# Attention output of four heads at a time, and softmax sums added off TensorE

### What is the reference?

```python
def _L0_xattn_ref(x, context, mask, Wq, Wkv, Wo, bo):
    q = x @ Wq
    k, v = jnp.split(context @ Wkv, 2, axis=-1)
    q, k, v = (heads(q), heads(k), heads(v))          # H, DH = 16, 64
    sim = jnp.einsum('bhid,bhjd->bhij', q, k) * SCALE
    sim = jnp.where(mask[:, None, None, :], sim, max_neg)
    sim = jnp.clip(sim, -5.0, 5.0)
    attn = jax.nn.softmax(sim, axis=-1)
    out = jnp.einsum('bhij,bhjd->bhid', attn, v)
    return out.transpose(0, 2, 1, 3).reshape(...) @ Wo + bo
...
x = x + jnp.tanh(g_xattn[0]) * _L0_xattn_ref(_layernorm(x), ctx, mask, Wq, Wkv, Wo, bo)
x = x + jnp.tanh(g_ffn[0]) * _L0_ffn_ref(_layernorm(x), gate_W, gate_b, wi_W, wi_b, wo_W, wo_b, lora_A, lora_B)
# _L0_ffn_ref: top1 = argmax(x @ gate_W.T + gate_b); per token the expert i = top1:
#   relu(x @ wi.T + wi_b + (x @ A_i.T) @ B_i.T) @ wo.T + wo_b
```

### Which lines change?

The step "apply" now does a unit of four heads: the 32 rows of PSUM of each block belong to one head, and the two halves of a head's 64 columns stand side by side in one bank (o_ps). The exponentials of the two key blocks of a pair are added in SBUF by a new step "sum", on VectorE for six pairs and on GpSimd for ten, and one product with ones per head takes that sum to a bank of its own (den_ps). So there is one set of these banks where there were two, and the exponentials have four slots where they had two. The step "norm" runs once per unit, without the add of the key blocks' sums. The rows of Wo are laid out for the new order. All five lists of steps are new; among other moves the remainders of wv, of both contexts, of one half of wo, of the gate and of two more pieces of wq and wk change from GpSimd to VectorE. `first` equals `b == 0` here, since WHOLE_STEPS is empty. The lists of ScalarE and of the DMA queue, also new, are left out below.

```diff
--- before.py
+++ after.py
@@ -3,42 +3,41 @@
 from contextlib import ExitStack
 
 TENSOR_ORDER = (
-    "fill 0.6, xT 0.0, q 0.0, k 0.0, q 0.1, scores 0.0, scores 0.1, k 0.1, v 0.0, v 0.1, k 0.2, v 0.2, "
-    "apply 0.0, scores 0.2, scores 0.3, v 0.3, q 0.2, apply 0.1, k 0.3, xT 1.0, apply 0.2, scores 0.4, "
-    "scores 0.5, q 0.3, apply 0.3, v 1.0, k 1.0, apply 0.4, scores 0.6, scores 0.7, v 1.1, apply 0.5, q 1.0, "
-    "apply 0.6, k 1.1, scores 1.0, scores 1.1, q 1.1, apply 0.7, q 1.2, v 1.2, scores 1.2, scores 1.3, "
-    "apply 1.0, v 1.3, apply 1.1, wo 0.0, k 1.2, wo 0.1, scores 1.4, scores 1.5, apply 1.2, q 1.3, apply 1.3, "
-    "k 1.3, x2T 0.0, apply 1.4, scores 1.6, gate 0.0, scores 1.7, apply 1.5, downT 0.0, up 0.0, add_lora 0.0, "
-    "up 0.1, add_lora 0.1, apply 1.6, up 0.2, add_lora 0.2, apply 1.7, wo 1.0, wo 1.1, wo_end 1.0, wo_end 1.1, "
-    "up 0.3, add_lora 0.3, y 0.0, x2T 1.0, y 0.1, gate 1.0, up 1.0, up 1.1, downT 1.0, up 1.2, add_lora 1.0, "
-    "add_lora 1.1, add_lora 1.2, up 1.3, add_lora 1.3, y 1.0, y_end 1.0, y 1.1, y_end 1.1")
+    "xT 0.0, fill 0.6, q 0.0, k 0.0, k 0.1, q 0.1, scores 0.0, scores 0.1, v 0.0, k 0.2, q 0.2, scores 0.2, "
+    "scores 0.3, v 0.1, v 0.2, v 0.3, xT 1.0, apply 0.0, scores 0.4, scores 0.5, q 0.3, k 0.3, apply 0.1, "
+    "v 1.0, q 1.0, k 1.0, scores 0.6, scores 0.7, apply 0.2, k 1.1, q 1.1, scores 1.0, scores 1.1, apply 0.3, "
+    "v 1.1, scores 1.2, scores 1.3, q 1.2, k 1.2, apply 1.0, scores 1.4, scores 1.5, wo 0.0, wo 0.1, q 1.3, "
+    "k 1.3, apply 1.1, x2T 0.0, scores 1.6, v 1.2, v 1.3, gate 0.0, scores 1.7, apply 1.2, downT 0.0, up 0.0, "
+    "up 0.1, apply 1.3, add_lora 0.0, add_lora 0.1, wo 1.0, up 0.2, wo 1.1, add_lora 0.2, wo_end 1.0, "
+    "wo_end 1.1, up 0.3, add_lora 0.3, y 0.0, x2T 1.0, y 0.1, gate 1.0, up 1.0, up 1.1, downT 1.0, up 1.2, "
+    "add_lora 1.0, add_lora 1.1, add_lora 1.2, up 1.3, add_lora 1.3, y 1.0, y_end 1.0, y 1.1, y_end 1.1")
...
 VECTOR_ORDER = (
-    "x_stats 0.0, x_stats 0.1, x_norm 0.0, bounds 0.0, xT 0.0, biases 0.0, lo:wq 0.0, lo:wk 0.0, q 0.0, "
-    "lo:wq 0.1, k 0.0, lo:wk 0.1, clip 0.0, q 0.1, clip 0.1, k 0.1, x_stats 1.0, x_stats 1.1, k 0.2, clip 0.2, "
-    "norm 0.0, x_norm 1.0, q 0.2, clip 0.3, norm 0.1, k 0.3, clip 0.4, clip 0.5, xT 1.0, q 0.3, norm 0.2, "
-    "norm 0.3, clip 0.6, k 1.0, norm 0.4, clip 0.7, q 1.0, norm 0.5, clip 1.0, k 1.1, clip 1.1, q 1.1, "
-    "norm 0.6, norm 0.7, q 1.2, clip 1.2, clip 1.3, norm 1.0, norm 1.1, x2 0.0, lo:lora 0.0, x2_stats 0.0, "
-    "k 1.2, x2 0.1, x2_stats 0.1, clip 1.4, x2_norm 0.0, clip 1.5, norm 1.2, q 1.3, norm 1.3, k 1.3, x2T 0.0, "
-    "clip 1.6, choose 0.0, norm 1.4, clip 1.7, up 0.0, norm 1.5, norm 1.6, norm 1.7, up 0.1, o 1.3, up 0.2, "
-    "x2 1.0, x2 1.1, x2_stats 1.0, x2_stats 1.1, up 0.3, x2_norm 1.0, y 0.0, x2T 1.0, y 0.1, choose 1.0, "
-    "up 1.0, up 1.1, up 1.2, up 1.3, y 1.0, y 1.1")
+    "x_stats 0.0, x_stats 0.1, x_norm 0.0, lo:wk 0.0, bounds 0.0, xT 0.0, lo:wq 0.0, ctx 0.0, q 0.0, lo:wk 0.1, "
+    "k 0.0, lo:wq 0.1, k 0.1, lo:wv 0.0, q 0.1, clip 0.0, lo:wq 0.2, clip 0.1, k 0.2, x_stats 1.0, x_stats 1.1, "
+    "q 0.2, lo:wv 0.1, clip 0.2, x_norm 1.0, lo:wk 0.3, clip 0.3, norm 0.0, xT 1.0, sum 0.3, ctx 1.0, q 0.3, "
+    "k 0.3, clip 0.4, clip 0.5, norm 0.1, sum 0.5, lo:wo 0.0, q 1.0, biases 0.0, clip 0.6, k 1.0, clip 0.7, "
+    "norm 0.2, sum 0.7, clip 1.0, k 1.1, clip 1.1, q 1.1, norm 0.3, clip 1.2, lo:gate 0.0, clip 1.3, q 1.2, "
+    "sum 1.1, k 1.2, clip 1.4, x2 0.0, norm 1.0, x2 0.1, x2_stats 0.0, x2_stats 0.1, q 1.3, x2_norm 0.0, "
+    "sum 1.4, clip 1.5, k 1.3, x2T 0.0, clip 1.6, norm 1.1, choose 0.0, clip 1.7, norm 1.2, sum 1.7, o 1.1, "
+    "lo:lora 0.0, up 0.0, norm 1.3, o 1.3, up 0.1, x2 1.0, x2_stats 1.0, up 0.2, x2 1.1, x2_stats 1.1, up 0.3, "
+    "x2_norm 1.0, y 0.0, x2T 1.0, y 0.1, choose 1.0, up 1.0, up 1.1, up 1.2, up 1.3, y 1.0, y 1.1")
 GPSIMD_ORDER = (
-    "x_rstd 0.0, ctx 0.0, lo:wv 0.0, ones 0.0, lo:wk 0.2, lo:wv 0.1, x_rstd 1.0, lo:wq 0.2, lo:wk 0.3, ctx 1.0, "
-    "lo:wq 0.3, o 0.0, o 0.1, residual 0.0, lo:wo 0.0, o 0.2, lo:gate 0.0, lo:wo 0.1, o 0.3, lo:wi 0.0, "
-    "residual 1.0, x2_rstd 0.0, x2_bias 0.0, o 1.0, lo:wi 0.1, lo:wf 0.0, o 1.1, o 1.2, lo:wf 0.1, x2_rstd 1.0, "
+    "ones 0.0, x_rstd 0.0, lo:wk 0.2, x_rstd 1.0, sum 0.0, sum 0.1, sum 0.2, lo:wq 0.3, o 0.0, sum 0.4, "
+    "sum 0.6, o 0.1, o 0.2, lo:wi 0.0, o 0.3, sum 1.0, lo:wo 0.1, residual 0.0, sum 1.2, residual 1.0, sum 1.3, "
+    "lo:wf 0.0, x2_rstd 0.0, o 1.0, x2_bias 0.0, sum 1.5, lo:wf 0.1, sum 1.6, lo:wi 0.1, o 1.2, x2_rstd 1.0, "
     "x2_bias 1.0")
...
@@ -86,6 +85,8 @@
         in_order(text) for text in (TENSOR_ORDER, SCALAR_ORDER, VECTOR_ORDER, GPSIMD_ORDER, SYNC_ORDER)]
 
     WHOLE = WHOLE_STEPS
+    VECTOR_SUMS = [(b, p) for what, b, p in VECTOR if what == "sum"]
+    GPSIMD_SUMS = [(b, p) for what, b, p in GPSIMD if what == "sum"]
     VECTOR_O = [(b, u) for what, b, u in VECTOR if what == "o"]
     GPSIMD_O = [(b, u) for what, b, u in GPSIMD if what == "o"]
 
@@ -121,7 +122,9 @@
 
         cT = [(sb(f"cT_hi{b}", [128, KC, M], F32R), of_context(c_lo[b])) for b in range(B)]
 
-        exp_s = sb("exp_s", [128, 2, 2, JC, T])
+        exp_s = sb("exp_s", [128, 4, 2, JC, T])
+
+        exp_sum = sb("exp_sum", [128, 4, 2, T])
 
         gate_in = sb("gate_in", [128, KC, GA])
         gate_w = sb("gate_w", [128, KC, 2, GA], F32R)
@@ -153,7 +156,6 @@
         o_raw = sb("o_raw", [128, 4, T])
         den_T = sb("den_T", [128, T])
         inverse = sb("inverse", [128, T])
-        den_sum = sb("den_sum", [128, T // 32])
         den_inv = sb("den_inv", [128, T // 32])
         oT = pair_of("oT", [128, NP, T])
 
@@ -168,7 +170,8 @@
         downT = sb("downT", [128, T], F32R)
 
         s_ps = [ctx.enter_context(nc.psum_tensor(f"s_ps{i}", [128, 2, JC, T], F32)) for i in range(2)]
-        o_ps = [ctx.enter_context(nc.psum_tensor(f"o_ps{i}", [128, 2, T], F32)) for i in range(2)]
+        o_ps = ctx.enter_context(nc.psum_tensor("o_ps", [128, 2, T], F32))
+        den_ps = ctx.enter_context(nc.psum_tensor("den_ps", [128, T], F32))
         g_ps = [ctx.enter_context(nc.psum_tensor(f"g_ps{i}", [128, 512], F32)) for i in range(2)]
 
 
@@ -181,13 +184,13 @@
 
         q_mm, k_mm, v_mm = event("q_mm", NG), event("k_mm", NG), event("v_mm", 4)
         xT_mm, x2T_mm = event("xT_mm", 1), event("x2T_mm", 1)
-        s_mm, pv_mm = event("s_mm", NP), event("pv_mm", NP)
+        s_mm, pv_mm = event("s_mm", NP), event("pv_mm", NU)
         wo_mm, gate_mm, downT_mm = event("wo_mm", IT), event("gate_mm", 1), event("downT_mm", 1)
         up_mm, y_mm = event("up_mm", 4), event("y_mm", IT)
 
         q_hi, k_hi, v_hi = event("q_hi", NG), event("k_hi", NG), event("v_hi", 4)
         xT_hi, x2T_hi = event("xT_hi", 1), event("x2T_hi", 1)
-        exp_done, den_added = event("exp_done", NP), event("den_added", NP)
+        exp_done = event("exp_done", NP)
         o_hi, downT_ready, inter_hi = event("o_hi", NU), event("downT_ready", 1), event("inter_hi", 4)
 
         q_lo, k_lo = event("q_lo", NG), event("k_lo", NG)
@@ -195,8 +198,8 @@
         stats_done, moments_done = event("stats_done", IT), event("moments_done", IT)
         x_normed = event("x_normed", 1)
         clipped, den_turned, inverted, inv_spread, o_normed = (
-            event("clipped", NP), event("den_turned", NP), event("inverted", NP), event("inv_spread", NP),
-            event("o_normed", NP))
+            event("clipped", NP), event("den_turned", NU), event("inverted", NU), event("inv_spread", NU),
+            event("o_normed", NU))
         x2_ready = event("x2_ready", IT)
         stats2_done, moments2_done = event("stats2_done", IT), event("moments2_done", IT)
         x2_normed = event("x2_normed", 1)
@@ -209,6 +212,7 @@
         def sem_of(name):
             return ctx.enter_context(nc.semaphore(name))
 
+        vector_sum, gpsimd_sum = sem_of("vector_sum"), sem_of("gpsimd_sum")
         vector_o_lo, gpsimd_o_lo = sem_of("vector_o_lo"), sem_of("gpsimd_o_lo")
         x_loaded, ctx_loaded, ctx_hi, ctx_lo = [
             [sem_of(f"{name}{b}") for b in range(B)] for name in ("x_loaded", "ctx_loaded", "ctx_hi", "ctx_lo")]
@@ -234,6 +238,17 @@
             users = [step[2] for step in WHOLE if step[0:2] == ("k", b)]
             if users:
                 wait(eng, k_mm, b, max(users))
+
+        def wait_sum(eng, b, p):
+
+            if (b, p) in VECTOR_SUMS:
+                eng.wait_ge(vector_sum, VECTOR_SUMS.index((b, p)) + 1)
+            else:
+                eng.wait_ge(gpsimd_sum, GPSIMD_SUMS.index((b, p)) + 1)
+
+        def sum_of(p):
+
+            return exp_sum[:, p % 4, :, :], exp_s[:, p % 4, :, 0, :], exp_s[:, p % 4, :, 1, :]
 
         def wait_o_lo(eng, b, u):
 
@@ -363,6 +378,10 @@
                     wait_whole_keys(pool, b)
                     pool.tensor_tensor(cT[b][1], of_context(c_in[b]), as_f32(cT[b][0][:, :, :]), ALU.subtract) \
```

(72 more changed lines are left out.)

### Where does the old version spend its time?

One profiled execution on the slowest core, in us unless ns is written; L12 is line 12 of the kernel. 1 busy time (PEld: TensorE's weight loads), 2 busy tenths in 40 slices (PEclk: granted clock), 3 DMA queues, 4 the chain that ended last, 5 costly groups with the idle time before them and its releaser, 6 DMA issues.

```text
span 134.2 us, 2954 instructions; the slowest of 8 cores (131.9 to 134.2 us)
## 1 busy us (share of the span) xinstructions
PE 124.1 (92%) x1190; PEld 102.4 (76%) x1190; DVE 96.4 (72%) x203; ACT 56.7 (42%) x84; POOL 46.0 (34%) x55
## 2 busy tenths in 40 slices
PE   5978999999999999999997998499999889999991
PEld 5967978687777766977597965256977889899990
DVE  0437791298998599899999699959997995360711
ACT  3135957736746634387517372163433011102400
POOL 3230389246310860401990069600035504200000
PEclk9999999999999999999999999779999999999998
DMA  3799999500000000000097000000000000110011
GB/s 110 174 243 340 343 324 250 195 5 0 2 5 0 0 0 5 2 0 5 7 264 181 5 0 0 0 5 0 0 0 7 0 0 0 39 44 0 0 39 39
DMA packets 3885, 8.83 MB, mean 66 GB/s; under 512 B 560, under 2 KB 1072, under 8 KB 3872
## 3 DMA queue, kind: packets, MB, share of 16 engines
q1 hardware_dynamic: 3872, 8.65, 21.6%
HBM read 8.13 MB, written 0.52 MB: 64 GB/s over the span
## 4 chain that ended last, share of the span: by engine, by line
PE 67%; DVE 28%; issue 2%; ACT 1%; POOL 0%; POOLq 0%; DVEq 0%
DVE den_sum L737 8%; PE o_ps L549 8%; PE s_ps L535 6%; DVE s_ps L729 6%; PE g_ps L628 6%; PE g_ps L482 4%; PE g_ps L495 4%; PE o_ps L453 4%; PE g_ps L490 4%; PE o_ps L554 3%; PE g_ps L604 3%; PE s_ps L604 3%; PE g_ps L632 3%; PE g_ps L505 3%; PE g_ps L512 2%; PE g_ps L508 2%
## 5 line engine op out<-in xcount | busy, mean ns | idle before, releaser
L729 DVE SCALAR_TENSOR_TENSOR s_ps<-s_ps,bound 128x1024 f32<-128x1024 f32 x16 | 19.4, 1226 | 7.0 <-PE s_ps L535 6.9
L369 POOL TENSOR_TENSOR oT_lo<-o_raw,oT_hi 128x512 fp32r<-128x512 f32 x7 | 9.0, 1287 | 29.5 <-ACT oT_hi L389 29.5
L423 ACT ACTIVATE exp_s<-s_ps 128x1024 f32<-128x1024 f32 x16 | 16.3, 1022 | 4.7 <-DVE s_ps L729 4.2
L549 PE MATMUL o_ps<-exp_s,v 128*32 128x256 f32 x256 | 18.0, 400 | 0.2 <-issue 0.2
L737 DVE TENSOR_TENSOR den_sum<-den_T 64x8 f32<-64x8 f32 x32 | 17.5, 547 | 0.8
L549 PEld LDWEIGHTS o_ps<-exp_s,v 128*32 128x32 f32 x256 | 6.9, 112 | 6.3 <-issue 2.4
L554 PE MATMUL o_ps<-exp_s,ones 128*32 128x256 f32 x128 | 10.2, 390 | 0.0
L389 ACT ACTIVATE oT_hi<-o_raw 128x512 fp32r<-128x512 f32 x8 | 5.0, 628 | 10.1 <-DVE o_raw L748 7.2
L389 ACT ACTIVATE qT_hi<-g_ps 128x512 fp32r<-128x512 f32 x8 | 4.8, 597 | 7.5 <-PE g_ps L495 7.5
L389 ACT ACTIVATE v<-g_ps 128x512 f32<-128x512 f32 x8 | 4.8, 598 | 7.1 <-PE g_ps L512 7.0
L640 DVE TENSOR_TENSOR kT_lo<-g_ps,kT_hi 128x512 fp32r<-128x512 f32 x8 | 5.5, 683 | 2.9 <-ACT kT_hi L389 2.8
(11 more groups left out here) (133 smaller groups left out, 313.9 us busy)
## 6 DMA issues: line engine op xcount, KB each, us to landing
wq_in<-in_Wq SPq DMA_DIRECT2D x4, 256.0 KB, 9.2
wk_in<-in_Wk SPq DMA_DIRECT2D x4, 256.0 KB, 8.5
wv_in<-in_Wv SPq DMA_DIRECT2D x2, 512.0 KB, 9.4
wi_in<-in_wi SPq DMA_DIRECT2D x2, 512.0 KB, 8.4
wf_in<-in_wf SPq DMA_DIRECT2D x2, 512.0 KB, 9.6
wo_in<-in_Wo SPq DMA_DIRECT2D x2, 512.0 KB, 13.6
c_in<-in_ctxT SPq DMA_DIRECT2D x2, 257.0 KB, 9.4
x_s<-in_x SPq DMA_DIRECT2D x2, 256.0 KB, 5.8
```

The costliest lines, as they stand in the source:

```text
L369: pool.tensor_tensor(oT[1][:, 2 * k:2 * k + 2, :], o_raw[:, slot:slot + 2, :], as_f32(oT[0][:, 2 * k:2 * k + 2, :]), ALU.subtract).then_in ...
L423: act.activation(exp_s[:, k % 2, :, :, :], s_ps[k % 2][:, :, :, :], ACT.Exp, scale=SCALE) \
L549: pe.matmul(o_ps[k % 2][rows, 0, :], v[:, j, 2 * k + h, 32 * d:32 * d + 32], exp_s[:, k % 2, h, j, :], start=j == 0, stop=False, skip_grou ...
L729: dve.scalar_tensor_tensor(s, s, -LIMIT, limit.to_broadcast([128, 2 * JC, T]), ALU.max, ALU.min).then_inc(clipped, 1)
```

### How fast was the old version?

| what | value |
|---|---|
| time, median of 3 runs | 137.11 us (136.07 to 139.09) |
| profiled execution, own time | 135.97 us |
| its span on the profiled core (slowest of 8) | 134.2 us |
| spans of all cores | 131.9, 132.0, 134.0, 134.2, 133.0, 134.0, 132.0, 132.2 us |
| mean granted clock of these cores | 0.998, 0.999, 0.985, 0.985, 1.0, 0.985, 1.0, 0.998 |
| TensorE (PE) busy | 124.1 us, 92% |
| VectorE (DVE) busy | 96.4 us, 72% |
| ScalarE (ACT) busy | 56.7 us, 42% |
| GpSimd (POOL) busy | 46.0 us, 34% |
| chain that ended last, by engine | PE 67%, DVE 28%, issue 2%, ACT 1% |

### What was expected?

It took TensorE (busy 92%) and VectorE (28% of the chain) to bound the attention part by turns. Sum: 137.1 - 3.4 (TensorE) - 2.5 (stops) - 1 (clock) + 0.9 (late sums, start) = 131.1 us, range 128.0 to 135.0.

### Did it help?

Faster: a run takes 9.5% less time than it did.

| what | before | after |
|---|---|---|
| time, median | 137.22 us (136.07 to 139.09, 4 runs) | 123.75 us (123.62 to 123.99, 4 runs) |
| ratio, 95% interval | | 0.9046, 0.8988 to 0.9104 |
| profiled execution, own time | 135.97 us | 123.85 us |
| its span, slowest core | 134.2 us | 121.9 us |
| TensorE busy | 124.1 us, 92% | 115.6 us, 95% |

The kernel became 13.4 us faster (9.5% by the ratio), outside the predicted range of 128.0 to 135.0 us.

What follows compares the result with a forecast made beforehand.

Steps and rivals of the forecast that it cites:

- The term for VectorE: TensorE's waits for VectorE at the norm turns: 2.5 us back from shorter stops and 1 us from the clock.
- two stops of TensorE: TensorE stood still 2.3 us before a transpose waiting for VectorE and 0.9 us for the last oT; 2.5 us expected back.
- 1 us of clock: Lowered clock behind the stop on the profiled core; cores without it were 2 us shorter, half of that counted.
- The term for TensorE: Dense TensorE time in the attention part: 3.4 us less, at most 5.1, against a 0.9 us loss.
- The halved products with ones: On TensorE in the applies, records with ones fall from 128 to 64, saving 3.4 us, at most 5.1.
- VectorE's balance: Small adds and half of both transposes go, six sums and weight remainders come: 14 us less VectorE work.
- GpSimd's ten sums: Ten sums of exponentials on GpSimd at about 1.29 us each, 13 us, while it gives remainders away.
- The loss of 0.9 us for late sums and a rougher start: Guessed loss of 0.9 us at the start and where sums come late, set against the gains.
- The rival: Each apply waits for the previous unit's norm, and GpSimd's sums come late: 138 us; slower given 0.05.

### Why was the prediction wrong?

It forecast 131.1 us (128.0 to 135.0); measured were 123.75 us. The direction was right. Two terms of its sum were too small: the stops and the lowered clock that VectorE's adds brought about were counted in part only, and a cost on TensorE, that of changing between kinds of step, was left out altogether.

**The main cause.** Two things, of about equal size, made the kernel faster. First, VectorE no longer stands behind GpSimd in the 32 small adds of the softmax sums. With the second operand of these adds moved from SBUF to PSUM in the kernel before and nothing else changed (the sums then have other values), it went from 136.38 to 129.65 us: 6.7 us (the ratio of 0.9531, with its interval, stands for 3.9 to 5.5%). Second, TensorE has about 6 us less of dense time: the difference between that run and the changed kernel is 129.65 - 123.75 = 5.9 us. On core 6 of both the span is 126.9 against 120.8 us and TensorE's busy time 121.2 against 114.5 us. The 0.7 us that is left of the 13.4 us lies between two measurements of the kernel before (137.11 and 136.38 us).

**The term for VectorE: 3.5 us forecast, 6.7 measured.** The prediction took 17.5 us of adds at a mean of 547 ns as VectorE's work, and as their price in time it counted part of two stops of TensorE, 2.5 of 3.2 us, and 1 us of clock. The adds' median was 170 ns and their longest 2367 ns. Two adds in a row, 3.66 us together, ended at 69.11 us, where GpSimd's own instruction ended at 69.09 us. Each of the ten long adds ended 26 to 34 ns after the GpSimd instruction under which it had begun, and with one operand in PSUM none took over 168 ns. That is what the Trainium skill states on its page "SBUF — State Buffer", section "Who interferes with whom": a VectorE instruction with two SBUF inputs contends with a GpSimd instruction that reads SBUF. The trace agrees, by these ends. Once the adds were free, all three stops of TensorE that hung on the norm turns went (2.3, 0.9 and 0.7 us, 3.9 us together; the third was not in the prediction). An undisturbed core went from 132.0 to 126.9 us. The rest is the slow cores: in the kernel before, three of eight ran at half clock (1.2 GHz) behind the 2.3 us stop, as on this core from 86 to 87 us (busy time of TensorE, its weight loads, VectorE, ScalarE and GpSimd, then the granted clock, here 0.50):

```profile
86.00:87.00 1.00, 1.00 (x8) 0.66 (x11) 0.88 (x5) 0.11 (x1) 0.20 (x1) 0.50 0.00 0
```

They took 134.0 to 134.2 us, the others 131.9 to 133.0, and the slowest core is the time. Half of those 2 us had been counted; in the changed kernel no core lost more than a trace of it (clock 0.997 to 1.0, spans 120.4 to 121.9 us).

**The term for TensorE: 3.4 us less 0.9 us forecast, 5.9 measured.** The halved products with ones were sized right: eight still take 0.43 us, now 8 times and not 16. With the products with ones made for each key block again, and no sums ahead of them, the changed kernel took 126.23 us, 2.5 us more, which is the 3.4 us less the 1.0 us that TensorE waits for a late sum. What the prediction did not have is the cost of going from one kind of step to another. Counted from the lists, TensorE changes between full-width, 64-row and 32-column steps 43 times before and 29 times after, since 16 applies became 8 and the new order puts more steps of one kind side by side. 16 changes put into the changed kernel cost 2.5 us against a control without them (126.60 and 124.11 us), or 3.2 us with a wait that they hid: 0.16 to 0.2 us each, so by estimate 2.2 to 2.8 us for 14, if all kinds of change cost alike. It could be read in the chain before: the first matmuls behind an apply took 0.66 us, the next 0.47; and the first 16 matmul records of an apply took 1.00 us where eight in its middle took 0.43, which is 0.14 us more than at that pace. The page "TensorEngine Tiling (Array Packing)" of the Trainium skill, section "Key Properties", says that a change of the tiling mode drains TensorE; that each change cost 0.16 to 0.2 us here agrees. Together, 3.4 us and 2.2 to 2.8 us less the 1.0 us of the late sum are 4.6 to 5.2 us; the last 0.7 to 1.3 of the 5.9 us were not taken apart.

**What held.** VectorE's balance was put at 14 us less and came to 12.3 us (96.4 to 84.1); GpSimd's ten sums at 13 us, and took 13.3. The loss of 0.9 us for late sums and a rougher start was called a guess, and its size came out by luck: one stop of 1.0 us for a late sum, and no rougher start (TensorE's waits there, on the slowest cores, add up to 2.5 us after and 2.6 us before). The rival, that one set of banks would stall each apply behind the norm of the unit before, did not come: no wait of an apply for a norm stands among TensorE's stops on any core. Other steps always lie between two applies, which is likely why; no run put two of them side by side.

**Steps or orders.** With the changed steps in the old orders the kernel took 126.36 us, and 125.44 us in the two of four executions in which no core had a lowered clock. So the steps carry 10 to 11 us and the new orders 1.7 to 2.6 us. Of these, four changes fewer explain 0.6 to 0.8 us; the rest, and why the clock of single cores fell in the old orders and not in the new ones, was not taken apart. The amount of VectorE's and GpSimd's work is not what bounds the changed kernel: without the sums VectorE was busy 6.8 us less and GpSimd 12.7 us less, and the kernel was slower.

### What carries over to other kernels?

Compare the mean of a group of small instructions with its median and its maximum before you price it: the mean here was three times the median, and the difference was waiting. An instruction of another engine that ends at the same moment, again and again, names what was waited for. Here one operand in PSUM ended it. On a dense TensorE, count the changes between tile shapes as a term of its own, and group steps of one shape.

### What did the runs show of the hardware that was not expected?

- An add of 64x8 elements with both operands in SBUF took up to 2367 ns while GpSimd worked on SBUF, and 164 to 168 ns each with one operand in PSUM. Two adds in a row can each wait: in the pair of 3.66 us the first ended behind one GpSimd instruction of 1.28 us, and GpSimd had begun its next, of 2.42 us, 0.08 us before the second add, which ended behind that.
- It is not gone in the changed kernel. Its sums have two SBUF operands too: 983 ns in the mean on VectorE where the shortest took 679 and the longest 2406, and behind that longest one TensorE stood for 1.0 us. The remainder of the gate weights, 80 columns, took 1250 ns on VectorE, from 56.95 to 58.20 us under a GpSimd instruction from 56.80 to 58.10 us, where GpSimd had done it in 359.
- Going between full-width (128x128) and 32-column (128x32) products on TensorE cost 0.16 to 0.2 us a change.
- A stop of TensorE of 2.3 us was followed on three of eight cores by half clock for about 3 us, on five by none, in the same execution. Where it came, it cost about 2 us on top of the stop.
